# A two-layer perceiver step on one core: transposes of the identity in PE's opening, broadcast rows spread by PE, and new order tables

## The chip, the cores and the metric

The kernel runs on one core of a Trainium2 chip. The metric is the device time in microseconds of one execution; lower is better. The engines are PE (TensorE, matmuls and transposes), DVE (VectorE), ACT (ScalarE), POOL (GpSimd) and SP (SyncE, which here only issues DMAs).

## The reference

All tensors are float32. x has 8 batches of 32 rows of 128; the context has 8 batches of 512 rows of 128. Each step is added to x:

```
x = x + L0_xattn(layernorm(x), ctx, ctx)      # 16 heads of 8, biases on q, k, v and out
x = x + L0_attn(layernorm(x))                 # differential, causal: softmax(A1) - lam * softmax(A2), 16 heads
x = x + L0_ffn(layernorm(x))                  # 8 experts, top 2 of softmax + gate_b, and one shared expert
x = x + L1_xattn(ctx, layernorm(x), mask)     # keys: normalised ctx (g_media, b_media) and latents (g_latent, b_latent)
x = x + L1_attn(layernorm(x))                 # linear: cumulative sums, bias_b + alpha * bias_t
x = x + L1_ffn(layernorm(x))                  # 8 experts of 512, top 2
lam = exp(sum(q1 * k1)) - exp(sum(q2 * k2)) + 0.8      # per head
```

## The kernel before, in words

The 256 rows of x are two tiles t of 128 (four batches each). The program is a set of named blocks, as `prep.b.k`, `scores0.b.g` or `weight.w13T.e`; each engine has a table of block names (PE_ORDER, ACT_ORDER, DVE_ORDER, POOL_ORDER) and works through it in that order. A block in two tables is a piece of work that passes between engines: PE fills a PSUM bank, and ACT or DVE, whichever has the block in its table, copies it out. Seven banks go round as a ring: PE's nth job waits until job n - 7 is copied. One more bank, `acc`, collects attention outputs. Engines wait for each other through semaphores, always in the order of their tables, so a block that waits holds up all behind it.

The order of work: `start` transposes three weights of layer 0 (bank w0T) and the normalised x, and projects q. For each batch b of the context, `prep.b.0` transposes its four 128-row chunks, `prep.b.1` makes k (k0T), `prep.b.2` makes v; `scores0.b.g` is one tile of scores (PE, then maximum on DVE and exponential on ACT), `p0T` transposes the probabilities, `av0` multiplies them with v. Between these stand the `weight` blocks, which transpose weights by PE: w2T (layer 0's second expert weights), w13T, w11T, w12T, wkT; m12 multiplies low-rank weights of layer 1's linear attention. `cstat.b` (DVE) and `cnorm.b.k` (POOL) normalise the context for layer 1; `mask.n` (POOL) turns the mask into numbers. Once per tile: `heads0`, `out0`, `ln`, `xT`, then the differential attention (`dproj`, `dval`, `dscore`, `dsoft`, `dprob`, `daT`, `dpv`, `drms`, `doT`, `dout`), then the expert steps (`gate0`, `best0`, `hid0`, `act0`, `y0`), then layer 1 (`lat`, `q1`, `qk`, `scores1`, `p1T`, `av1`, `out1`, `lin`, `hid1`, `y1`).

Nearly all loads are issued by SP in one fixed list: x, three weights, context 0 to 3, eight rows broadcast to 128 partitions (six rows of 128, gate_b, alpha; semaphore bc_loaded), context 4 and 5, w2 (two DMAs), context 6 and 7, w1 and w3 of layer 0, then some 35 small loads with the mask near the end, and layer 1's weights. ACT issues three rows of biases. `cnorm.0.0` on POOL waits for all eight broadcast loads:

```
                if k == 0:
                    if b == 0:
                        pool.wait_ge(bc_loaded, 16 * 8)
                    pool.wait_ge(cstat_ready, b + 1)
```

`lam_dots` and `lam_end` compute lam on all 128 partitions alike, from four loads that broadcast to 128 partitions.

Of the kernel before, what the change touches and what calls it, by code (L numbers as in the profile page):

```python
# [47 lines left out]
weight.m12.0 scores0.2.0 scores0.2.1 scores0.2.2 scores0.2.3 scores0.3.0 scores0.3.1 scores0.3.2 scores0.3.3
prep.5.1 prep.5.2 prep.6.0 p0T.2.0 weight.w11T.2 weight.w11T.3 av0.1.2 av0.1.3 p0T.2.1 p0T.2.2 weight.w11T.4 p0T.2.3
p0T.3.0 weight.w11T.5 av0.2.0 av0.2.1 av0.2.2 av0.2.3 weight.w13T.8 prep.6.1 prep.6.2 prep.7.0 p0T.3.1 p0T.3.2  # L50
p0T.3.3 scores0.4.0 scores0.4.1 scores0.4.2 scores0.4.3 scores0.5.0 scores0.5.1 scores0.5.2 scores0.5.3 av0.3.0
av0.3.1 av0.3.2 sums0.0 p0T.4.0 p0T.4.1 weight.woT.0 spread0.0 av0.3.3 weight.g.0 p0T.4.2 weight.w11T.6
# [29 lines left out]
prep.5.1 prep.5.2 p0T.2.1 p0T.3.0 weight.w13T.8 prep.6.1 scores0.4.0 scores0.4.1 scores0.4.2 scores0.4.3 scores0.5.0
scores0.5.1 sums0.0 scores0.5.2 scores0.5.3 p0T.4.0 weight.w12T.0 weight.w11T.6 p0T.4.3 prep.7.2 weight.w12T.1
xT.1.0 scores0.6.0 scores0.6.1 scores0.6.2 dproj.0 scores0.6.3 p0T.5.0 p0T.5.1 dsoft.0.0 dsoft.0.1 p0T.6.0 p0T.5.2
p0T.5.3 scores0.7.0 daT.0 scores0.7.1 scores0.7.2 dpv.0 scores0.7.3 p0T.6.3 p0T.7.0 doT.0 weight.w12T.5 p0T.7.1
p0T.7.2 xT.2.0 gate0.0 hid0.0.0 p0T.7.3 sums0.1 hid0.0.1 act0.0.0 hid0.0.2 hid0.0.3 act0.0.1 weight.w12T.6 cwT0.0
# [1616 lines left out]
```

## Time and profile before

| | |
|---|---|
| median of 3 runs | 309.01 us (305.81 to 309.65) |
| the profiled execution, its own time | 304.84 us |
| its span, first to last instruction | 302.6 us |
| mean granted TensorE clock | 0.966 of full speed |
| busy: PE, DVE, ACT, POOL | 90%, 69%, 45%, 32% of the span |

The profile is of one execution. Busy shares are means over stages; a stage's limit is read from the stretch itself. The granted clock has two levels, 1.2 and 2.4 GHz, given as 0.5 and 1.00 of full speed; durations of equal instructions show the level too. On PE each float32 matmul is two instructions in the trace and each transpose one, and instructions overlap, so the time that one adds is read from the start of one group to the start of the next.

### The profile page before, as it was taken

Reading aid. Unit: us, or ns where it says so; the run is one execution under the profiler, and the core shown is the slowest. Engines: PE = TensorE matmul, PEld = TensorE weight load, DVE = VectorE, ACT = ScalarE, POOL = GpSimd, SP = SyncE. Lnnn points to the kernel's source line nnn. Section 1 sums busy time; section 2 is a strip of 40 time slices with the busy share of each in tenths; the row PEclk is TensorE's granted clock in tenths of the full one; section 3 lists DMA queues with packets and bytes.
Section 4 is the critical chain, followed back from the end, with each engine's and each line's share of the span. In section 5 each row is a group of like instructions: output and inputs, shape, how many; then the busy total and the mean of one; then the engine's idle time right before and its main releaser. Section 6 shows DMA issues by size and latency. Waiting matters only on the chain.

```text
span 302.6 us, 5885 instructions
## 1 busy us (share of the span) xinstructions
PE 271.6 (90%) x2036; PEld 197.7 (65%) x2036; DVE 209.7 (69%) x626; ACT 137.3 (45%) x358; POOL 97.2 (32%) x164
## 2 busy tenths in 40 slices
PE   3739998999995998776899999999999999999996
PEld 2524686776673687665665558857775556579995
DVE  4557887769799659978974668985557685316563
ACT  2204736827554555522474348542454255232441
POOL 2078079993400511370043342510054313000000
PEclk9968999999998699977999999999999999999999
DMA  6397496220410100000000000000000000000000
GB/s 188 90 348 233 124 325 177 70 71 0 143 37 0 37 3 0 1 2 0 2 0 0 3 0 3 0 1 2 0 2 0 0 0 2 1 2 1 11 0 9
DMA packets 16796, 14.30 MB, mean 47 GB/s; under 512 B 2344, under 2 KB 14336, under 8 KB 16640
## 3 DMA queue, kind: packets, MB, share of 16 engines
q1 hardware_dynamic: 16762, 13.94, 15.3%
q8 instruction: 16, 0.26, 0.4%
q14 instruction: 12, 0.10, 0.1%
q10 hardware_dynamic: 6, 0.00, 0.0%
HBM read 13.81 MB, written 0.13 MB: 46 GB/s over the span
## 4 chain that ended last, share of the span: by engine, by line
PE 60%; DVE 22%; issue 6%; DMA 3%; ACT 3%; SPq 3%; POOL 2%; POOLq 0%; DVEq 0%; ACTq 0%
PE banks L1272 47%; PE banks L1277 14%; DMA w12T<-in_L_ffn_sw 3%; SPq L460 3%; DVE nmax L983 3%; ACT big L719 2%; DVE stats L866 1%; DVE pT L861 1%; POOL small L550 1%; DVE tmp L1187 1%; DVE x_sb L1176 1%; POOL rstd L550 1%; DVE tmp L1197 1%; DVE kblk L1043 1%; ACT k0T L664 1%
## 5 line engine op out<-in xcount | busy, mean ns | idle before, releaser
L1277 PE MATMUL banks<-ident,big 128*128 128x128 f32 (+1 forms) x288 | 40.5, 275 | 0.0
L1277 PEld LDWEIGHTS banks<-ident,big 128*128 128x128 f32 (+1 forms) x288 | 32.4, 138 | 9.7 <-issue 7.7
L550 POOL TENSOR_TENSOR rstd<-rstd,minus_half 128x1 f32<-128x1 f32 (+2 forms) x21 | 15.6, 745 | 72.0 <-DVE rstd L871 59.9
L719 ACT ACTIVATE big<-big,nmax 128x544 f32<-128x544 f32 x32 | 23.9, 748 | 29.6 <-DVE nmax L1002 29.4
L629 POOL TENSOR_SCALAR big<-big,rinv 128x544 f32<-128x544 f32 x32 | 22.8, 732 | 40.9 <-DVE rinv L978 40.8
L664 ACT ACTIVATE pT<-banks 128x512 f32<-128x512 f32 (+2 forms) x43 | 24.0, 577 | 17.3 <-PE banks L1277 13.2
L1272 PE MATMUL banks<-pT,ctx_sb 128*128 128x512 f32 x64 | 31.6, 593 | 0.0
L719 ACT ACTIVATE big<-banks,nmax 128x512 f32<-128x512 f32 x32 | 21.7, 690 | 21.6 <-DVE nmax L983 21.5
L1002 DVE CUSTOM_DVE_ANT_0 big<-banks,negmask,nlat 128x512 f32<-128x512 f32 x32 | 23.8, 747 | 8.1 <-PE banks L1272 7.4
L861 DVE COPY pT<-banks 128x512 f32<-128x512 f32 (+1 forms) x31 | 20.8, 683 | 6.0 <-PE banks L1277 3.1
L983 DVE TENSOR_REDUCE nmax<-banks 128x1 f32<-128x512 f32 x32 | 19.9, 681 | 3.5 <-PE banks L1272 3.5
L1272 PE MATMUL banks<-xT,w13T 128*128 128x128 f32 x144 | 18.9, 280 | 1.5 <-DVE tmp L1189 0.9
L1272 PEld LDWEIGHTS banks<-xT,w13T 128*128 128x128 f32 x144 | 17.1, 192 | 2.9 <-DVE tmp L1189 1.9
L1272 PE MATMUL banks<-w12T,hid 128*128 128x128 f32 x128 | 17.0, 278 | 0.5 <-DVE hid L1244 0.3
L1272 PE MATMUL banks<-k0T,qblk 32*128 32x512 f32 x64 | 16.2, 669 | 1.1 <-ACT big L719 1.1
L1272 PEld LDWEIGHTS banks<-w12T,hid 128*128 128x128 f32 x128 | 15.4, 192 | 2.5 <-ACT hid L834 1.0
L1272 PE MATMUL banks<-xT,w11T 128*128 128x128 f32 x128 | 17.0, 278 | 0.0
L1272 PEld LDWEIGHTS banks<-xT,w11T 128*128 128x128 f32 x128 | 15.5, 192 | 2.3 <-issue 2.0
L834 ACT ACTIVATE hid<-banks,cols 128x128 f32<-128x128 f32 x40 | 11.5, 368 | 11.5 <-PE banks L1272 11.5
L1272 PE MATMUL banks<-ctxT,k0T 128*128 128x512 f32 x32 | 15.6, 601 | 0.0
L1272 PE MATMUL banks<-ctxT,wraw 128*128 128x512 f32 x32 | 15.6, 595 | 0.0
L550 POOL TENSOR_TENSOR small<-small,minus_half 128x16 f32<-128x16 f32 x2 | 5.8, 2908 | 29.4 <-DVE small L1133 29.4
(251 smaller groups left out, 554.5 us busy)
## 6 DMA issues: line engine op xcount, KB each, us to landing
wraw<-in_L_ffn_w SPq DMA_DIRECT2D x16, 256.0 KB, 3.5
ctx_sb<-in_ctx SPq DMA_DIRECT2D x8, 256.0 KB, 5.2
w11T<-in_L_ffn_w SPq DMA_DIRECT2D x4, 512.0 KB, 6.7
wkv<-in_L_xattn_Wkv SPq DMA_DIRECT2D x1, 1024.0 KB, 5.7
w12T<-in_L_ffn_w SPq DMA_DIRECT2D x1, 512.0 KB, 8.5
w12T<-in_mask_BxS_bk SPq DMA_DIRECT2D x1, 512.0 KB, 4.7
wq<-in_L_xattn_Wq SPq DMA_DIRECT2D x1, 512.0 KB, 6.6
wout<-in_L_xattn_Wout SPq DMA_DIRECT2D x1, 512.0 KB, 7.9
```

The costliest lines, as they stand in the source:

```text
L460: sp.dma_start(dst, src).then_inc(loaded, 16)
L550: return nc.gpsimd.tensor_tensor(dst, src, minus_half[:, 0:src.shape[1]], ALU.pow)
L629: nc.gpsimd.tensor_scalar(t, t, rinv[:, k:k + 1], 1.0, ALU.mult, ALU.mult).then_inc(p_ready, 1)
L664: copied(nc.scalar.activation(dst, src, ACT.Copy), key)
L719: return nc.scalar.activation(dst, src, ACT.Exp, bias=nmax[:, k:k + 1], scale=scale, accum_out=rsum[:, k:k + 1])
L834: ins = nc.scalar.activation(hid[:, e % 2, k, :], bank(key)[:, P * k:P * k + P], ACT.Relu, bias=cols[:, 22 + KH * e + k:23 + KH * e + k])
L861: copied(nc.vector.tensor_copy(dst, src), key)
L866: ins = nc.vector.bn_stats(stats[:, at + i, :], src)
L983: nc.vector.tensor_reduce(nmax[:, k:k + 1], bank(("scores0", b, g)), AX, ALU.max, negate=True).then_inc(s_max, 1)
L1002: copied(nc.vector.tensor_tensor_reduce(out=big[:, (b % 2) * G + g, 0:S], in0=bank(key), in1=negmask[:, b, :], scale=-1.0, scalar=nlat[:, ...
L1272: return nc.tensor.matmul(dst, lhsT, rhs, start=start, stop=stop, tile_position=at)
L1277: return nc.tensor.transpose(dst, src, ident[0:k, 0:k])
```

## The change

PE gets a helper, `warm(n)`, that transposes the identity n times into `acc`, which nothing reads before it is overwritten: 14 times ahead of the wait for the first weights, twice and three times in `start`, four times ahead of the first k0T.

The eight broadcast rows are now read to one partition each, by eight loads on ACT's queue instead of SP's. The new blocks `bcast.0` (512 columns) and `bcast.1` (265 columns) spread them to 128 partitions by matmuls with a row of ones; DVE copies the first, ACT the second. Waits for bc_loaded become waits for these copies; on POOL the wait moves from `cnorm.0.0` to `cnorm.0.1`. lam is computed on one partition, from loads to one partition, and spread by the new block `lam_rows` (PE, DVE).

All four order tables are new. In the opening, PE's w2T blocks go behind the first score blocks, and m12 comes directly after `rows`; on DVE `prep.0.1` goes to ACT and `lam_end` before `out0.0`; on POOL the masks come early.

```
 PE_ORDER = """
-start prep.0.0 prep.0.1 prep.0.2 prep.1.0 weight.w2T.0 weight.w2T.1 prep.1.1 scores0.0.0 scores0.0.1 scores0.0.2
-prep.1.2 prep.2.0 scores0.0.3 scores0.1.0 scores0.1.1 scores0.1.2 scores0.1.3 weight.w13T.0 prep.2.1 prep.2.2
-prep.3.0 p0T.0.0 weight.w13T.1 rows p0T.0.1 av0.0.0 prep.3.1 p0T.0.2 prep.3.2 p0T.0.3 prep.4.0 av0.0.1 av0.0.2
-weight.w13T.2 prep.4.1 weight.w13T.3 p0T.1.0 weight.w13T.4 weight.w13T.5 weight.w13T.6 prep.4.2 weight.wkT.0 p0T.1.1
...
+start prep.0.0 prep.0.1 prep.0.2 prep.1.0 scores0.0.0 prep.1.1 scores0.0.1 bcast.0 scores0.0.2 scores0.0.3 bcast.1
+prep.1.2 prep.2.0 weight.w13T.0 weight.w13T.1 scores0.1.0 scores0.1.1 scores0.1.2 scores0.1.3 p0T.0.0 p0T.0.1
+weight.w13T.2 prep.2.1 p0T.0.2 prep.2.2 weight.w13T.3 prep.3.0 av0.0.0 av0.0.1 av0.0.2 rows weight.m12.0
+weight.w13T.4 p0T.0.3 weight.w13T.5 p0T.1.0 prep.3.1 p0T.1.1 av0.0.3 av0.1.0 av0.1.1 weight.wkT.0 p0T.1.2 prep.3.2
...
 ACT_ORDER = """
-loads start prep.0.0 prep.0.2 prep.1.0 scores0.0.0 scores0.0.1 scores0.0.2 scores0.0.3 prep.2.0 scores0.1.0
-scores0.1.1 weight.w13T.0 scores0.1.2 scores0.1.3 prep.2.2 p0T.0.0 weight.w13T.1 rows prep.3.1 prep.3.2 p0T.0.3
...
+loads start prep.0.0 prep.0.1 prep.1.0 prep.1.1 prep.0.2 scores0.0.0 scores0.0.1 scores0.0.2 scores0.0.3 bcast.1
+prep.1.2 weight.w13T.0 scores0.1.0 scores0.1.1 scores0.1.2 scores0.1.3 p0T.0.0 weight.w13T.2 weight.w13T.3 p0T.0.2
...
 DVE_ORDER = """
-start cstat.0 cstat.1 cstat.2 cstat.3 cstat.4 prep.0.1 heads_q.0 weight.w2T.0 weight.w2T.1 prep.1.1 scores0.0.0
-scores0.0.1 scores0.0.2 heads_q.1 prep.1.2 scores0.0.3 scores0.1.0 scores0.1.1 scores0.1.2 cstat.5 scores0.1.3
-prep.2.1 cstat.6 prep.3.0 p0T.0.1 p0T.0.2 consts weight.w13T.2 prep.4.1 p0T.1.0 cstat.7 weight.w13T.6 weight.wkT.0
...
+start cstat.0 heads_q.0 cstat.1 cstat.2 cstat.3 scores0.0.0 cstat.4 scores0.0.1 scores0.0.2 scores0.0.3 bcast.0
+prep.2.0 cstat.5 scores0.1.0 scores0.1.1 weight.w13T.1 scores0.1.2 scores0.1.3 p0T.0.1 lam_dots cstat.6 prep.2.2
+prep.2.1 weight.w13T.4 weight.m12.0 p0T.1.0 heads_q.1 cstat.7 prep.4.0 weight.w2T.0 p0T.1.3 weight.w13T.6
+weight.w2T.1 prep.4.2 weight.w11T.0 scores0.2.0 scores0.2.1 scores0.2.2 scores0.2.3 scores0.3.0 scores0.3.1
...
 POOL_ORDER = """
-start cnorm.0.0 cnorm.0.1 consts cnorm.0.2 cnorm.1.0 mask.0 cnorm.1.1 cnorm.1.2 cnorm.2.0 cnorm.2.1 mask.1 cnorm.2.2
-cnorm.3.0 cnorm.3.1 cnorm.3.2 cnorm.4.0 mask.2 cnorm.4.1 cnorm.4.2 cnorm.5.0 cnorm.5.1 mask.3 cnorm.5.2 bias ln.1.0
-cnorm.6.0 drms.0 cnorm.6.1 ln.2.0 hid0.0.0 hid0.0.1 hid0.0.2 hid0.0.3 hid0.0.4 hid0.0.5 cnorm.6.2 hid0.0.6 ln.1.1
...
+start cnorm.0.0 consts mask.0 cnorm.0.1 cnorm.0.2 mask.1 cnorm.1.0 cnorm.1.1 mask.2 cnorm.1.2 cnorm.2.0 bias
+cnorm.2.1 cnorm.2.2 cnorm.3.0 cnorm.3.1 cnorm.3.2 cnorm.4.0 cnorm.4.1 mask.3 cnorm.4.2 cnorm.5.0 cnorm.5.1 ln.1.0
+cnorm.5.2 cnorm.6.0 cnorm.6.1 cnorm.6.2 drms.0 cnorm.7.0 ln.2.0 hid0.0.0 hid0.0.1 hid0.0.2 hid0.0.3 ln.1.1 hid0.0.4
...
-CHAIN += [(("lam_end",), ("dprob", 0, 0)), (("rows",), ("heads0", 0)), (("weight", "g", 0), ("lin", 0))]
+CHAIN += [(("lam_end",), ("lam_rows",)), (("lam_rows",), ("dprob", 0, 0)), (("rows",), ("heads0", 0)), (("weight", "g", 0), ("lin", 0))]
...
-            for i, n in enumerate(("L0_xattn_bo", "L1_xattn_bout", "L1_xattn_g_media", "L1_xattn_b_media",
-                                   "L1_xattn_g_latent", "L1_xattn_b_latent")):
-                load(bc[:, i, :], d[n].partition_broadcast(P), bc_loaded)
-            load(gb[:], d["L0_ffn_gate_b"].partition_broadcast(P), bc_loaded)
-            load(alpha[:], d["L1_attn_alpha"].partition_broadcast(P), bc_loaded)
...
-                load(lam_in[:, i, :, :], d["L0_attn_lambda_" + n].partition_broadcast(P), self_loaded)
+                load(lam_in[:, i, :, :], d["L0_attn_lambda_" + n].rearrange("(o h) e -> o h e", o=1), self_loaded)
...
-                pool.wait_ge(bc_loaded, 16 * 8)
+                wait_copied(pool, ("bcast", 0))
...
-                    if b == 0:
-                        pool.wait_ge(bc_loaded, 16 * 8)
...
                 if k == 1:
+                    if b == 0:
+                        wait_copied(pool, ("bcast", 0))
                     step(nc.gpsimd.tensor_tensor(ctx_sb[:, b], ctx_sb[:, b], broadcast(bc[:, 2, :], 1, C), ALU.mult))
...
+                for k, n in enumerate(("L0_xattn_bo", "L1_xattn_bout", "L1_xattn_g_media", "L1_xattn_b_media",
+                                       "L1_xattn_g_latent", "L1_xattn_b_latent")):
+                    load(one_row[:, k, :], d[n].rearrange("(o n) -> o n", o=1), bc_loaded)
+                load(one_row2[:, 0:E], d["L0_ffn_gate_b"].rearrange("(o n) -> o n", o=1), bc_loaded)
+                load(one_row2[:, E:], d["L1_attn_alpha"].rearrange("(o n) -> o n", o=1), bc_loaded)
...
+            def bcast_(k):
+                n = min(512, 6 * D + E + 1 - 512 * k)
+                copy_job(("bcast", k), bcast[:, 512 * k:512 * k + n], bank(("bcast", k))[:, 0:n])
...
-                    dve.wait_ge(bc_loaded, 16 * 8)
+                    wait_copied(dve, ("bcast", 1))
...
-                step(nc.vector.tensor_tensor(lam[:, 2, :], lam[:, 1, :], lam[:, 0, :], ALU.subtract))
-                step(nc.vector.tensor_scalar(lam[:, 2, :], lam[:, 2, :], -0.8, None, ALU.add))
+                step(nc.vector.tensor_tensor(lam[0:1, 2, :], lam[0:1, 1, :], lam[0:1, 0, :], ALU.subtract))
+                nc.vector.tensor_scalar(lam[0:1, 2, :], lam[0:1, 2, :], -0.8, None, ALU.add).then_inc(lam_ready, 1)
...
+            def lam_rows():
+                copy_job(("lam_rows",), lam[:, 1, :], bank(("lam_rows",))[:, 0:16])
+                wait_copied(dve, ("lam_rows",))
...
+            def warm(n):
+                for _ in range(n):
+                    tr(acc[:, 0:P], ident[:])
             def start():
                 pe.wait_ge(ident_ready, 1)
+                warm(14)
                 pe.wait_ge(w0_loaded, 48)
                 for i in range(3):
                     ins = tr(bank("w0T")[:, P * i:P * i + P], w0raw[:, i, :])
                 filled(ins, "w0T")
                 pe.wait_ge(b0_loaded, 48)
                 filled(tr(bank("b0T")[:, 0:3], rows[0:3, :]), "b0T")
+                warm(2)
                 pe.wait_ge(ln_done, 1)
                 key = ("xT", 0, 0)
                 wait_bank_free(pe, key)
                 for t in range(NT):
                     ins = tr(bank(key)[:, P * t:P * t + P], xln[:, t, :])
                 filled(ins, key)
+                warm(3)
                 wait_copied(pe, key)
                 wait_bank_free(pe, "q0T")
                 filled(mm(bank("q0T")[:, 0:T], w0T[:, 0, :], xT[:]), "q0T")
+            def bcast_(k):
+                key = ("bcast", k)
+                pe.wait_ge(bc_loaded, 16 * 8)
+                wait_bank_free(pe, key)
+                src = one_row.rearrange("o k n -> o (k n)")[:, 512 * k:min(512 * k + 512, 6 * D)]
+                ins = mm(bank(key)[:, 0:src.shape[1]], ident[0:1, 0:1].to_broadcast([1, P]), src)
+                if k:
+                    ins = mm(bank(key)[:, 2 * D:2 * D + E + 1], ident[0:1, 0:1].to_broadcast([1, P]), one_row2)
+                filled(ins, key)
+            def lam_rows():
+                pe.wait_ge(lam_ready, 1)
+                wait_bank_free(pe, ("lam_rows",))
+                filled(mm(bank(("lam_rows",))[:, 0:16], ident[0:1, 0:1].to_broadcast([1, P]), lam[0:1, 2, :]), ("lam_rows",))
...
                 if k == 1:
+                    if b == 0:
+                        warm(4)
                     wait_copied(pe, ("ctxT", b))
                     wait_bank_free(pe, key)
```

## Rows read from the trace of the kernel before

**Rows 1.** Stretches: us from:to, length, busy us (instructions) per engine, granted PE clock, DMA share, GB/s.
```profile
4.20:8.00 3.80, 3.22 (x11) 2.15 (x12) 3.12 (x18) 1.14 (x4) 0.48 (x1) 1.00 0.92 308
8.00:14.00 6.00, 5.24 (x17) 3.41 (x15) 3.40 (x26) 1.50 (x4) 0.00 (x0) 1.00 0.29 53
14.00:20.00 6.00, 0.03 (x1) 0.06 (x1) 2.74 (x12) 0.56 (x1) 3.13 (x7) 0.80 0.99 321
20.00:25.00 5.00, 5.00 (x16) 2.55 (x16) 2.16 (x4) 0.00 (x0) 4.38 (x14) 0.56 1.10 349
25.00:90.00 65.00, 61.36 (x606) 45.63 (x604) 53.75 (x124) 39.03 (x98) 38.16 (x59) 1.00 0.42 125
90.00:150.00 60.00, 47.72 (x444) 37.73 (x445) 49.12 (x140) 25.95 (x69) 15.08 (x23) 0.89 0.02 6
150.00:280.00 130.00, 129.44 (x785) 87.58 (x784) 83.19 (x256) 59.39 (x154) 33.98 (x51) 1.00 0.00 1
```

**Rows 2.** Waits of the first 30 us: total us, times, longest.
```profile
POOL rstd L550 <- DMA alpha<-in_L_attn_alpha: 11.9, 1, 11.9
...
PE banks L1277 <- DMA w12T<-in_L_ffn_sw: 6.0, 1, 6.0
...
PE banks L1277 <- DMA w12T<-in_L_xattn_Wv: 4.3, 1, 4.3
```

**Rows 3.** Order of time, first 36 us, POOL's identity and PE: start, us, engine, line, operation.
```profile
1.23 0.29 POOL L559 TENSOR_SCALAR_AFFINE_SELECT ident<-ident 128x128 f32<-128x128 f32 x1 [0.24 <-POOL ident L558]
...
7.55 1.06 PE L1277 MATMUL banks<-ident,ctx_sb 128*128 128x128 f32 x4
...
9.30 2.07 PE L1272 MATMUL banks<-ctxT,w0T 128*128 128x512 f32 x2 [0.69 <-ACT ctxT L664]
...
19.97 1.94 PE L1277 MATMUL banks<-ident,w12T 128*128 128x128 f32 x8 [6.04 <-DMA w12T<-in_L_ffn_sw]
...
25.03 1.16 PE L1272 MATMUL banks<-w0T,ctxT 128*128 128x128 f32 x8
...
26.56 2.59 PE L1272 MATMUL banks<-k0T,qblk 32*128 32x512 f32 x10
...
30.53 1.10 PE L1272 MATMUL banks<-ctxT,w0T 128*128 128x512 f32 x2 [0.79 <-ACT ctxT L664]
...
31.46 1.05 PE L1272 MATMUL banks<-w0T,ctxT 128*128 128x128 f32 x8
...
32.35 0.60 PE L1277 MATMUL banks<-ident,ctx_sb 128*128 128x128 f32 x4
...
33.89 0.83 PE L1277 MATMUL banks<-ident,w12T 54*128 54x54 f32 x4
```

**Rows 4.** Order of time, first 36 us: DMAs issued on ACT's and SP's queue.
```profile
1.58 0.26 ACTq L667 DMA_DIRECT2D w12T<-in_L_xattn_bv  x1
...
7.95 0.43 SPq L460 DMA_DIRECT2D alpha<-in_L_attn_alpha  x1
...
20.62 1.50 SPq L460 DMA_DIRECT2D w12T<-in_L_xattn_Wo  x1
...
34.08 0.43 SPq L460 DMA_DIRECT2D uu<-in_L_attn_U_t  x1
```

**Rows 5.** DMA issues, last load of the lin group: count, KB, us to landing.
```profile
uu<-in_L_attn_U_t SPq DMA_DIRECT2D x1, 16.0 KB, 3.2
```

**Rows 6.** Order of time on DVE: statistics, a maximum, the scalings of lam_end.
```profile
30.80 0.86 DVE L866 BATCH_NORM_STATS2 stats<-ctx_sb 128x6 f32<-128x128 f32 x4
...
32.25 0.68 DVE L983 TENSOR_REDUCE nmax<-banks 128x1 f32<-128x512 f32 x1
...
85.42 0.48 DVE L1080 TENSOR_SCALAR wso<-wso,cols 128x128 f32<-128x128 f32 x2
```

**Rows 7.** Order of time on POOL from 15 us: first mask, first ln.
```profile
39.43 1.21 POOL L620 TENSOR_SCALAR negmask<-w12T 128x512 bf16<-128x512 uint8 x2 [9.63 <-DMA w12T<-in_mask_BxS_bk]
...
79.06 1.54 POOL L550 TENSOR_TENSOR rstd<-rstd,minus_half 128x1 f32<-128x1 f32 x2 [8.09 <-DVE rstd L871]
```

More of the change, by code:

```diff
@@ L48 @@
[L48 to L52, printed above, removed]
@@ new lines @@
+weight.w11T.3 weight.w13T.8 av0.2.0 av0.2.1 av0.2.2 av0.2.3 weight.w11T.4 p0T.3.0 p0T.3.1 weight.w11T.5 p0T.3.2
+prep.6.1 prep.6.2 p0T.3.3 prep.7.0 scores0.4.0 scores0.4.1 scores0.4.2 scores0.4.3 scores0.5.0 scores0.5.1
+scores0.5.2 scores0.5.3 av0.3.0 sums0.0 weight.w11T.6 p0T.4.0 p0T.4.1 av0.3.1 av0.3.2 spread0.0 av0.3.3
+weight.w11T.7 weight.w12T.0 prep.7.1 weight.woT.0 out0.0 p0T.4.2 p0T.4.3 weight.w12T.1 prep.7.2 av0.4.0 av0.4.1
+xT.1.0 scores0.6.0 scores0.6.1 scores0.6.2 scores0.6.3 dproj.0 dval.0 weight.w12T.2 dscore.0 lam_rows p0T.5.0
@@ L82 @@
[L82 to L86, printed above, removed]
@@ new lines @@
+scores0.3.2 weight.w11T.2 scores0.3.3 weight.w11T.1 consts p0T.2.3 prep.6.0 prep.5.2 weight.w2T.2 p0T.3.0 p0T.3.2
+prep.6.2 prep.6.1 scores0.4.0 scores0.4.1 scores0.4.2 scores0.4.3 sums0.0 scores0.5.0 scores0.5.1 scores0.5.2
+scores0.5.3 p0T.4.1 p0T.4.0 spread0.0 heads0.0 lam_end out0.0 p0T.4.2 ln.1.0 xT.1.0 weight.woT.0 prep.7.2
+scores0.6.0 scores0.6.1 scores0.6.2 scores0.6.3 dproj.0 dval.0 weight.w12T.2 dsoft.0.0 dsoft.0.1 lam_rows dprob.0.0
+dprob.0.1 p0T.6.1 scores0.7.0 scores0.7.1 scores0.7.2 p0T.6.2 drms.0 scores0.7.3 sums0.1 doT.0 p0T.7.2 weight.w12T.4
@@ L185, in jobs_of @@
         return ["rowsT", "bias0T", "w0oT"]
+    if kind in ("bcast", "lam_rows"):
+        return [(kind, *a)]
     if kind == "prep":
@@ L343, in build @@
         odT = qdT
-        lam_in = view(hid, 0, 4, 16, 8)
+        bc = view(bcast, 0, 6, D)
+        gb = view(bcast, 6 * D, E)
+        alpha = view(bcast, 6 * D + E, 1)
+        lam_in = view(hid, 0, 4, 16, 8, parts=1)
+        one_row = view(tmp, 0, 6, D, parts=1)
+        one_row2 = view(hid, 4 * 16 * 8, E + 1, parts=1)
         scan = view(tmp, 0, 3, P, parts=65)
@@ L836, in hid1 @@
                 copied(ins, key)
-            parts = {"start": start, "loads": loads, "rows": rows_, "prep": prep, "weight": weight, "scores0": scores0, "scores1": scores1, "p0T": p0T,
+            parts = {"start": start, "loads": loads, "rows": rows_, "bcast": bcast_, "prep": prep, "weight": weight, "scores0": scores0, "scores1": scores1, "p0T": p0T,
                      "sums0": lambda t: copy_job(("sums0", t), rT, bank(("sums0", t))[0:16, 0:P]), "lam_dots": lam_dots, "p1T": p1T, "yT": yT_, "xT": xT_, "dproj": dproj, "dsoft": dsoft,
@@ L1672, in b1 @@
                 project(("b1", t), 1, lambda k: cwT[0:E, :], lambda k: b2y[:])
[L1674 removed]
+            parts = {"start": start, "rows": rows_, "bcast": bcast_, "prep": prep, "weight": weight, "scores0": scores0, "p0T": p0T, "sums0": sums0, "spread0": spread0, "lam_rows": lam_rows, "av0": av0, "out0": out0, "xT": xT_,
                      "dproj": dproj, "dval": dval, "dscore": dscore, "daT": daT, "dpv": dpv, "doT": doT, "dout": dout,
```

147 lines of the change are left out of this document (75 added, 72 removed).

## Prediction

> **What bounds the kernel now.** The page comes first: PE is at work in 90% of the span (the table above). A share says little when stages differ, so the second view is the table of stretches [rows 1]. From 150 to 280 us PE works 129.44 of 130 us, from 25 to 90 us 61.36 of 65; from 90 to 150 only 47.72 of 60, with DVE at 49.12; and from 14 to 20 it works 0.03 of 6. So there are three kinds of time: an opening in which PE waits, two stretches bound by PE, and one in between that hangs on a chain through DVE. What is done earlier at 25 us should end earlier, if the middle passes it on.
>
> The third view, the waits of the first 30 us, says what the opening waits for [rows 2]: PE 6.0 us for the second DMA of the w2 block (in_L_ffn_sw), POOL 11.9 us for alpha, the last broadcast row. The stretches show why both are late: from 8 to 14 us the DMA engines move 53 GB/s, against 308 before and 321 and 349 after [rows 1]. The reads in flight there are the eight broadcasts, of which SP issues the last at 7.95 [rows 4].
>
> The fourth view, the order of time, shows the clock [rows 3]. Four transposes take 1.06 us at 7.55 and 0.60 at 32.35; the pair of 512-column matmuls of a k0T takes 2.07 at 9.30 and 1.10 at 30.53. The slow ones are at the level of 1.2 GHz, the fast ones at 2.4. The granted clock says 1.00 until 14 us, so that column isn't to be trusted there; it says 0.56 from 20 to 25 [rows 1], while PE works without a pause. PE is thus at half rate in all that these rows show of the first 20 us.
>
> **The change, part by part.** *Warm transposes.* 14 stand before the wait for w0, 2 and 3 in the waits for xln and xT, 4 ahead of the first k0T. At the low level one costs 0.22 us (eight in 1.94, four in 1.06 [rows 3]). POOL has the identity at 1.52, so the 14 end at 4.6 to 4.8; w0 lands at 4.3, which is what PE waits for now [rows 2]. They cost some 0.5 us there. The other nine go where PE waits for a copy or for xln, and q0T is quicker if the clock is up. I take the first k0T at 9.3, as before, with bounds of 8.6 (q0T at twice the speed) and 11.3 (nine more at 0.22, all in the way).
>
> Do they lift the clock? No row shows what transposes alone do to it: before the stretch that reads 1.00 [rows 1] PE had done eight transposes from 19.97 and then matmuls [rows 3]. By the Trainium skill ("TensorE: Matmul & The Clock Gate", Part 4: PE-mode transpose) a transpose does not count as work for the clock as a matmul does. By that, these 23 would change nothing before k0T; the rival below prices it.
>
> *The order of PE.* The two w2T blocks that met the late DMA go behind the attention of batch 0. I compare the orders at one block, the v0 of batch 1, at 25.03 before [rows 3]. At the high level: a k0T 0.93 (30.53 to 31.46), a v0 0.89 (31.46 to 32.35), four transposes 0.60, a score tile 0.52 (five in 2.59). From 9.3 the new order has two k0T, one v0, four transposes, four scores and two row-spreading matmuls: 1.86 + 0.89 + 0.60 + 2.08 + 1.04 = 6.5, so 15.8. That is 9.2 earlier, less 1.2 for the w2T still to be done: **PE's lead is 8.0**. The spreading matmul (one row, up to 512 columns) isn't in the trace; it lies between a score tile, 0.52, and a k0T, 0.93; I take the tile, which contracts over few rows too. DVE copies it in about 0.7, which counts below.
>
> *The DMAs.* The eight broadcasts leave SP and come back as eight single rows on ACT. From 4.2 us on the engines move 1.17 MB by 8 us, 0.32 by 14, 1.93 by 20 and 0.74 by 22.12, when SP has issued Wo, the last of the large group [rows 1, 4]: 4.16 MB, of which the broadcasts were 0.39. The other 3.77 at 335 GB/s (between 321 and 349) are through at 15.4: SP is **6.7 ahead**. The lower end is 5.0 (the six slow microseconds less 0.32 MB at 321), the upper 7.1 (at 349, from 4.2). Then SP goes on at one issue in some 0.45 us as before; the four lambda loads, now to one partition, save up to 0.2 each, as the single rows on ACT cost 0.26 against 0.43. That makes **7.5**, with ends of 5.0 and 7.9.
>
> *ACT's queue.* Eight more issues at 0.26 [rows 4] hold ACT 2.1 us longer; its first copy, of w0T, can't start before the 14 transposes and three more, at 5.3. Nothing, then. At twice that price each, that copy and all of PE behind it come 2 us late.
>
> *New waits.* PE waits for the rows at the first spreading, near 12.7, with scores and v0 queued behind it. They are issued by 4 us; the cover is 8 us, and if it's gone each microsecond counts. The block m12 now stands right after "rows", with av, k0T and w13T queued behind: it waits for ten loads, the last issued at 34.08 and landing 3.2 later [rows 4, 5]. That was 37.3 and becomes 29.8. PE gets there near 30: the end of "rows", 34.7, less 8.0, plus four blocks of 0.60 and three of av, some 0.9, which now come before it. So m12 ties PE to the loads, and of the leads, 8.0 and 7.5, the smaller goes on.
>
> *DVE.* Up to the k0T of batch 2 it has, from about 8.3: six statistics at 1.45 (30.80 to 32.25), eight maxima and six copies at up to 0.68, a lambda block and a qblk, some 1.6 [rows 6]: 19.8, so 28.1, ahead of PE's 30. It isn't the bound.
>
> *POOL.* The masks come second now, and cnorm queues behind them, ln.1.0 at last. The mask landed at 39.43 and now at 31.9. From there POOL had 31.5 us of work (to 70.97, 8.09 before 79.06 [rows 7]); it now has some 5 more, three pieces of batch 0 and 1 that it used to do in the wait. 68.4, and ln.1.0 is asked for at 79.06 - 7.5 = 71.6. Hidden, with 3 us to spare.
>
> *The lambda end.* lam_end, whose scalings alone are 0.48 [rows 6], leaves DVE's chain for a place where DVE waits for PE; lam_rows brings a copy of 16 columns and a p0T copy now stands ahead of ln.1.0, at most 0.68. I count zero, within 1; PE's one-row matmul lies under dsoft.
>
> **The sum.** A lead of 7.5 at 30 us, carried through 25 to 90 (PE), 90 to 150 (a chain that starts that much earlier) and 150 to 280 (PE): the profiled execution, 302.6 of span and 304.84 of time, becomes 295.1 and 297.3. It lies 4.2 below the median of the runs, 309.01, so the median becomes **301.5**.
>
> **Rivals.** *The transposes do not lift the clock.* Then PE goes on at half rate from 9.3 until matmuls lift it: two k0T, a v0, transposes and a score take 7.8 instead of 3.9, PE's lead is 8.0 - 3.9 = 4.1, and the time **304.9**. For it: no row shows the contrary. Against it: PE is busy almost without a gap from 1.5 on.
>
> *The middle keeps half of the lead.* From 90 to 150 no engine is saturated, the granted clock averages 0.89, and the order tables differ in nearly every line; a mask later than 35 would make ln.1.0 late here too. Half of 7.5 gone: **305.3**.
>
> *More than the lead.* If most of the 4.2 us by which ordinary runs exceed the profiled one arise in the opening, they go as well: 3 of them and a lead of 7.9 give **298.1**. For it: the opening hangs on DMA. Nothing shows where the runs differ.
>
> *Slower.* From 150 to 280 PE has 0.56 us of idle time in 130 [rows 1]; a new order can only add to it. PE takes its blocks in order, and one set ahead of its copy stalls all behind it. Each per cent of stalls costs 1.3 us: above 5.8% the lead is gone, and at 10.5% the kernel is 2% slower, **315.2**. Against it: layer 1's blocks keep their sequence (scores, transposes, av) in both tables.
>
> **How the numbers follow.** Forecast 301.5, chance 0.55, its own range 298.5 to 304; more than the lead 0.15; no lift 0.10; half kept 0.13; slower 0.07. Down to 295.5 takes in the upper ends and all of the runs' 4.2; up to 307 takes in both smaller gains with ACT's 2 us on one. 2%, about what a measurement of this kernel can tell from no change, is 302.8 here: the case of 0.15 and four fifths of the forecast lie below, 0.59; slower 0.06; the rest 0.35.
>
> **What would show it.** In the new profile: PE at work from 1.5 us on; four context transposes in 0.6, not 1.06, before the first k0T near 9.3; no DMA rate under 250 GB/s between 5 and 14 us; v0 of batch 1 near 15.8; m12 near 30 after a short wait for its loads; the mask at 32; the stretch without idle time starting near 143, not 150. I'm wrong if the DMA rate stays low without the broadcasts, if m12 waits for long, or if the lead is there at 40 and gone at 143.

## The result, and the profile after

The changed kernel takes 297.71 us (median of 4 runs, 297.49 to 300.02); the kernel before took 307.41 in the same measurement (median of 4 runs, 305.72 to 309.65). The comparisons leave out executions in a slower state (10 of 42 later ones of the kernel before, at a mean granted clock of 0.934 to 0.950, took 309 to 311 us; the others, at 0.944 to 0.972, took 304 to 309), and the median of 309.01 from which the forecast was made is as long as those. So compared, the ratio is 0.9757, with an interval of 0.9718 to 0.9796: faster, by 2.4%, about 7.5 us. The forecast, 301.5 of 309.01, was the same ratio, 0.976; the time itself came out 3.8 us lower. The profiled execution was forecast at 297.3 and took 297.70 after 304.84, with a span of 296.0 after 302.6: in the two profiles the change is worth 6.6 us of span.

The table of stretches of the changed kernel, beside [rows 1] (busy time of PE, PEld, DVE, ACT, POOL, then the granted clock, the DMA share and GB/s):

```profile
8.00:14.00 6.00, 5.75 (x28) 3.15 (x29) 5.37 (x32) 2.63 (x5) 5.25 (x16) 1.00 1.09 352
14.00:20.00 6.00, 5.47 (x39) 3.57 (x34) 5.90 (x23) 4.80 (x13) 0.65 (x4) 1.00 1.02 320
20.00:25.00 5.00, 4.41 (x31) 3.01 (x27) 4.93 (x17) 3.58 (x11) 0.00 (x0) 1.00 0.47 133
30.00:35.00 5.00, 3.21 (x40) 2.01 (x38) 4.72 (x15) 2.29 (x5) 4.08 (x4) 1.00 0.89 337
...
90.00:150.00 60.00, 48.69 (x457) 39.84 (x458) 49.16 (x146) 28.94 (x79) 13.94 (x24) 0.91 0.02 5
150.00:280.00 130.00, 128.63 (x805) 89.20 (x804) 79.90 (x245) 57.57 (x156) 32.88 (x49) 1.00 0.01 2
```

From 8 to 14 us the DMA engines move 352 GB/s, not 53, and from 14 to 20 PE works 5.47 us, not 0.03. PE's order of time, beside [rows 3]:

```profile
6.08 0.63 PE L1298 MATMUL banks<-ident,xln 128*128 128x128 f32 x2
...
7.18 0.70 PE L1293 MATMUL banks<-xT,w0T 128*128 128x256 f32 x2
7.72 0.60 PE L1298 MATMUL banks<-ident,ctx_sb 128*128 128x128 f32 x4
...
9.01 1.12 PE L1293 MATMUL banks<-ctxT,w0T 128*128 128x512 f32 x2 [0.25 <-ACT ctxT L666]
...
15.88 1.16 PE L1293 MATMUL banks<-w0T,ctxT 128*128 128x128 f32 x8
...
28.39 0.63 PE L1293 MATMUL banks<-lowr,w12T 128*128 128x64 f32 x4 [0.34 <-DMA uu<-in_L_attn_U_t]
...
34.86 0.63 PE L1298 MATMUL banks<-ident,wkv 128*128 128x128 f32 x4 [1.62 <-DMA wkv<-in_L_xattn_Wkv]
...
42.42 1.99 PE L1293 MATMUL banks<-k0T,qblk 32*128 32x512 f32 x14
...
74.86 0.33 PE L1298 MATMUL banks<-ident,xln 128*128 128x128 f32 x1 [1.15 <-DVE xln L885]
```

The context transposes take 0.60 us where they took 1.06, the k0T at 9.01 takes 1.12 where it took 2.07, and the v0 of batch 1 starts at 15.88, not 25.03. Then PE waits for loads twice: 0.34 for m12's, 1.62 for wkv. SP's issues of these, beside [rows 4], and the mask on POOL, beside [rows 7]:

```profile
12.71 1.50 SPq L467 DMA_DIRECT2D w12T<-in_L_xattn_Wo  x1
...
26.59 0.43 SPq L467 DMA_DIRECT2D uu<-in_L_attn_U_t  x1
...
28.52 0.35 SPq L467 DMA_DIRECT2D wkv<-in_L_xattn_Wkv  x1
```

```profile
30.84 1.21 POOL L622 TENSOR_SCALAR negmask<-w12T 128x512 bf16<-128x512 uint8 x2 [16.12 <-DMA w12T<-in_mask_BxS_bk]
```

The chain of waits says the same: in the opening it runs over SP's issues until wkv lands, and only then over PE.

```profile
26.59 0.43 SPq L467
27.06 0.43 SPq L467
27.54 0.34 SPq L467
28.52 6.20 DMA wkv<-in_L_xattn_Wkv
34.86 1.06 PE banks L1298 x8
```

How far the changed kernel is ahead at the same block, from the two orders of time (starts on PE, us):

| block | before | after | ahead |
|---|---|---|---|
| v0 of batch 1 | 25.03 | 15.88 | 9.2 |
| first score of batch 2 | 50.01 | 42.42 | 7.6 |
| first score of batch 4 | 66.11 | 59.44 | 6.7 |
| xT.1.0 | 80.06 | 74.86 | 5.2 |
| daT.0 | 96.72 | 91.26 | 5.5 |
| gate0.0 | 110.17 | 103.31 | 6.9 |
| lat.0 | 138.96 | 131.02 | 7.9 |
| end | 302.6 | 296.0 | 6.6 |

At each of these blocks the two orders have done nearly the same work: they differ by at most two weight blocks of some 0.44 us each, which the change does later, by the row-spreading blocks, which only the change has, and by one attention block at the first line and three at daT.0.

### The profile page after: what moved, and what is told of

Same layout as the page of the kernel before. It is cut to its first block, busy times and chain, and to the rows that moved or that the text cites. A ratio compares the mean times of both kernels' runs of the same rounds, so it can differ in the third digit from the quotient of the medians.

```text
span 296.0 us, 5954 instructions
## 1 busy us (share of the span) xinstructions
PE 269.1 (91%) x2067; PEld 198.1 (67%) x2067; DVE 208.0 (70%) x617; ACT 141.9 (48%) x370; POOL 97.4 (33%) x164
## 4 chain that ended last, share of the span: by engine, by line
PE 59%; DVE 16%; SPq 9%; issue 6%; ACT 5%; DMA 2%; POOL 2%; DVEq 0%; ACTq 0%; POOLq 0%
PE banks L1293 47%; PE banks L1298 12%; SPq L467 9%; ACT big L730 3%; DMA wkv<-in_L_xattn_Wkv 2%; DVE x_sb L1196 2%; DVE tmp L1207 1%; DVE tmp L1217 1%; POOL big L631 1%; DVE xln L885 1%; POOL rstd L552 1%; DVE nmax L998 1%; DVE kblk L1058 1%; ACT k0T L666 1%; DVE tmp L1211 1%
## 5 line engine op out<-in xcount | busy, mean ns | idle before, releaser
L1298 PE MATMUL banks<-ident,big 128*128 128x128 f32 (+1 forms) x288 | 39.9, 276 | 0.9 <-DVE sc L1123 0.6
L666 ACT ACTIVATE pT<-banks 128x512 f32<-128x512 f32 (+2 forms) x48 | 26.5, 578 | 19.1 <-PE banks L1298 17.6
L872 DVE COPY pT<-banks 128x512 f32<-128x512 f32 (+1 forms) x26 | 17.5, 684 | 8.2 <-PE banks L1298 7.7
L845 ACT ACTIVATE hid<-banks,cols 128x128 f32<-128x128 f32 x44 | 12.5, 368 | 11.6 <-PE banks L1293 11.6
L1293 PE MATMUL banks<-k0T,qblk 32*128 32x512 f32 x64 | 14.7, 629 | 2.5 <-ACT big L730 1.6
L1293 PEld LDWEIGHTS banks<-pT,ctx_sb 128*128 128x128 f32 x64 | 11.0, 191 | 8.4 <-issue 8.1
L641 POOL TENSOR_SCALAR tmp<-tmp 128x128 f32<-128x128 f32 x18 | 6.1, 337 | 30.2 <-DVE tmp L1209 30.0
```

The lines of the kernel that those rows point to most:

```text
L641: nc.gpsimd.tensor_scalar(tmp[:, k % 2, 1, :], tmp[:, k % 2, 1, :], 7.0, -7.0, ALU.min, ALU.max).then_inc(l_ready, 1)
L666: copied(nc.scalar.activation(dst, src, ACT.Copy), key)
L845: ins = nc.scalar.activation(hid[:, e % 2, k, :], bank(key)[:, P * k:P * k + P], ACT.Relu, bias=cols[:, 22 + KH * e + k:23 + KH * e + k])
L872: copied(nc.vector.tensor_copy(dst, src), key)
L1293: return nc.tensor.matmul(dst, lhsT, rhs, start=start, stop=stop, tile_position=at)
L1298: return nc.tensor.transpose(dst, src, ident[0:k, 0:k])
```

## The experiments

**The transposes away.** All four calls of warm(n) are taken out; nothing else is changed. The first of the four:

```
             def start():
                 pe.wait_ge(ident_ready, 1)
-                warm(14)
                 pe.wait_ge(w0_loaded, 48)
```

> The changed kernel without the 23 transposes of the identity; the rows on one partition and the order tables stay. My theory (the lead is the DMAs' and the new order's): TensorE runs the first 20 us at its low level, the four context transposes before the first k0T take 1.06 us again and not 0.60, the first k0T starts near 9 still, and PE loses some 3 to 4 us up to the v0 of batch 1 (near 19 to 20, not 15.9). Part of that is absorbed where PE waits for loads anyway (m12, and the wkv load at 33 us), so the kernel is 1 to 3 us slower than the changed one: about 299 to 301 us. Rival (the clock lift is the gain): nearly all of the 7 us go, 304 us or more. Second rival (the transposes are worth nothing): within 0.5 us of 297.7.

It took 298.35 us (297.88 to 298.80), ratio 0.9783 [0.9738, 0.9829]: no difference from the change that can be measured. PE's order of time in this run:

```profile
7.62 1.06 PE L1298 MATMUL banks<-ident,ctx_sb 128*128 128x128 f32 x4
...
12.94 0.95 PE L1298 MATMUL banks<-ident,ctx_sb 128*128 128x128 f32 x4
...
18.31 1.16 PE L1293 MATMUL banks<-w0T,ctxT 128*128 128x128 f32 x8
...
29.58 0.56 PE L1293 MATMUL banks<-lowr,w12T 128*128 128x64 f32 x4
...
35.03 0.63 PE L1298 MATMUL banks<-ident,wkv 128*128 128x128 f32 x4 [0.66 <-DMA wkv<-in_L_xattn_Wkv]
...
42.59 1.99 PE L1293 MATMUL banks<-k0T,qblk 32*128 32x512 f32 x14
```

The clock lift is real, 1.06 against 0.60, and is worth 2.4 us at the v0 of batch 1 (18.31 against 15.88). Then it melts: at m12 it is 1.2 us (29.58 against 28.39), behind the wait for wkv 0.2. My theory had the mechanism right and its remainder too large (1 to 3 us expected, none found). The rival that the lift is the gain is out.

**The slow reads back.** The eight broadcast reads stand in SP's list again, beside the reads to one partition.

```
+            for i, n in enumerate(("L0_xattn_bo", "L1_xattn_bout", "L1_xattn_g_media", "L1_xattn_b_media",
+                                   "L1_xattn_g_latent", "L1_xattn_b_latent")):
+                load(spare[:, D * i:D * i + D], d[n].partition_broadcast(P), spare_loaded)
+            load(spare[:, 6 * D:6 * D + E], d["L0_ffn_gate_b"].partition_broadcast(P), spare_loaded)
+            load(spare[:, 6 * D + E:], d["L1_attn_alpha"].partition_broadcast(P), spare_loaded)
             load_ctx(4)
```

> The changed kernel, with the eight 128-partition broadcast reads put back in SP's old place as well, into space that nothing reads (ACT waits for them at the xT.1 copies, SP at the end). Nothing else is changed, and the fast rows are still there. My theory (the slow reads hold up the loads behind them): the DMA rate between 8 and 14 us is near 50 GB/s again, Wo is issued near 21 us and not 14, m12 starts near 36 and not 28.4, and 5 to 7 us of the 7.5 are lost: 303 to 305 us. Rival (the gain is PE's order and clock, the loads were hidden): PE's order doesn't ask for those loads before 28 us, and the time stays within 1 us of 297.7.

It took 305.95 us (305.29 to 309.19), ratio 1.0046 [1.0011, 1.0080]: with new order tables, transposes and fast rows in place, the whole gain is gone, a little more than I expected. Stretches, an issue of SP and PE's order of time:

```profile
8.00:14.00 6.00, 5.75 (x27) 2.63 (x24) 5.25 (x32) 2.63 (x5) 5.25 (x16) 1.00 0.29 51
14.00:20.00 6.00, 2.74 (x21) 2.10 (x18) 3.10 (x13) 1.89 (x6) 0.56 (x4) 0.91 0.96 317
20.00:25.00 5.00, 0.30 (x2) 0.33 (x3) 2.78 (x13) 1.90 (x6) 0.00 (x0) 0.50 1.10 349
```

```profile
20.25 1.50 SPq L469 DMA_DIRECT2D w12T<-in_L_xattn_Wo  x1
```

```profile
15.35 1.16 PE L1302 MATMUL banks<-w0T,ctxT 128*128 128x128 f32 x8
...
24.70 1.94 PE L1307 MATMUL banks<-ident,w11T 128*128 128x128 f32 x8 [7.75 <-DMA w12T<-in_L_ffn_sw]
...
36.47 0.63 PE L1302 MATMUL banks<-lowr,w12T 128*128 128x64 f32 x4
...
51.02 1.99 PE L1302 MATMUL banks<-k0T,qblk 32*128 32x512 f32 x14
```

PE is as far ahead as in the change at the v0 of batch 1 (15.35), and then stands 7.75 us for the first w13T weights. Wo is issued 7.5 us later than in the change, the first score of batch 2 starts 8.6 later. The new order's own lead buys nothing while the loads are late. The rival (the loads were hidden) is out.

**Only the transposes, in the kernel before.** The same four calls, ahead of the same waits.

> The kernel before, with the transposes of the identity alone, in the same four places. My theory: the clock is high by 7 us (the four context transposes 0.60 us, not 1.06), but PE meets the late w2 load all the same, stands still from near 13 to 19.5 us, and the clock is low again after that; the time is within 1 us of the kernel before. Rival (the clock lift is worth the gain by itself): 3 us or more faster than the kernel before.

306.67 us (305.35 to 309.29), ratio 1.0052 [1.0010, 1.0095]: no gain. PE meets the late w2 earlier and waits longer, 8.62 us where the kernel before waits 6.0 [rows 2], and comes back at the low level (a k0T in 1.91):

```profile
10.58 0.60 PE L1277 MATMUL banks<-ident,ctx_sb 128*128 128x128 f32 x4
19.81 1.94 PE L1277 MATMUL banks<-ident,w12T 128*128 128x128 f32 x8 [8.62 <-DMA w12T<-in_L_ffn_sw]
21.54 1.91 PE L1272 MATMUL banks<-ctxT,w0T 128*128 128x512 f32 x2
```

**The old order with the new loads,** with and without the transposes. The tables are those of before; the new blocks are put in:

```
 PE_ORDER = """
 start prep.0.0 prep.0.1 prep.0.2 prep.1.0 weight.w2T.0 weight.w2T.1
+bcast.0 bcast.1
 prep.1.1 scores0.0.0 ...
```

> The changed kernel with the four order tables of before; the three new blocks are put in behind w2T (bcast) and dscore (lam_rows). It has the single-partition row loads and the warm transposes. My theory (the DMAs give the lead, and the order only keeps PE from meeting them): without the broadcasts in SP's queue the second w2 load lands near 10 us, so the w2T blocks no longer stall 6 us, and most of the gain comes with the old order: 299 to 302 us. Rival (the new order is what gives the gain): 304 us or more, with PE waiting at w2T or behind it as before. Either way the loads of SP run as early as in the changed kernel, Wo near 14 us.

> Of the change only the single-partition rows and their spreading: the order tables of before, no transposes of the identity. My theory, after the runs so far: the loads give nearly all of the gain and the transposes nothing that lasts, so it is like the old order with the transposes, within 1 us of it, 300 to 302 us. Rival: with PE at its low level in the opening and no slack in the old order, 303 to 305 us.

With the transposes it took 301.39 us (299.00 to 303.33), ratio 0.9899 [0.9835, 0.9963]; without, 303.08 (297.13 to 305.62), 0.9784 [0.9695, 0.9873], too scattered to rank the two. The opening is clear. With the transposes, in the old order:

```profile
12.00 1.06 PE L1222 MATMUL banks<-ident,w12T 128*128 128x128 f32 x8 [1.13 <-DMA w12T<-in_L_ffn_sw]
...
16.72 1.16 PE L1217 MATMUL banks<-w0T,ctxT 128*128 128x128 f32 x8
...
42.72 2.02 PE L1217 MATMUL banks<-k0T,qblk 32*128 32x512 f32 x14
```

The wait for w2 is 1.13 us, not 6.0, without any reordering, and the first score of batch 2 starts at 42.72: 0.3 us behind the change's first profile and 1.3 ahead of its second (44.05, below), with two weight blocks more done by then (w11T.1 and w2T.2). So once the loads are quick, these rows show no gain of the new PE order in the opening. Without the transposes that score starts at 45.60, 2.9 us later; that is one profile, of an execution of 304.78 us, and whether the old order would need the transposes isn't shown. Between 42 us and the end the old order loses 0.7 us more in the profiled execution (span 297.0), and its other three runs took longer than that one (299.0). In its trace PE works without a pause at the low level in two stretches, the first of which is at the high level in the change. The old order first, in both stretches, then the change:

```profile
64.00:66.00 2.00, 2.00 (x10) 1.82 (x10) 1.02 (x2) 2.00 (x8) 0.00 (x0) 0.50 0.04 8
...
92.00:94.00 2.00, 2.00 (x18) 0.49 (x21) 1.19 (x3) 1.81 (x5) 0.00 (x0) 0.50 0.04 8
```

```profile
64.00:66.00 2.00, 2.00 (x28) 1.31 (x25) 1.60 (x4) 2.00 (x8) 1.89 (x5) 1.00 0.19 49
```

So what the new tables add, some 1.4% by the two ratios (0.9899 and 0.9757), comes after the opening, if it is there in general: in the same measurement as the old order, the change without its transposes took 297.88 to 298.80 us, the old order 299.00 to 303.33; the old order without the transposes is too scattered to confirm it. That it is the clock is argued, not shown. For it: the old order's mean granted clocks are 0.955 to 0.966, those of the change's ten executions 0.966 to 0.989, and at 0.966 both take about the same, 299.00 and 301.72 against 299.5 and 300.94. Which block of the tables does it was not tried.

**What makes the reads slow.** Two kernels go with the slow reads. One puts back only gate_b and alpha. The other reads as many bytes in as many pieces, but from different rows of memory:

```
-                load(spare[:, D * i:D * i + D], d[n].partition_broadcast(P), spare_loaded)
+            for i in range(6):
+                load(spare[:, D * i:D * i + D], d["ctx_1024"][i].rearrange("(p c) d -> p c d", c=C)[:, 0, :], spare_loaded)
```

> The changed kernel with only the two shortest of the eight 128-partition reads put back in SP's queue, gate_b (32 bytes to each partition) and alpha (4 bytes), into space that nothing reads. If such a read costs by its pieces, one for each partition, two of eight cost a quarter of the six slow microseconds: Wo is issued 1.2 to 2 us later than in the changed kernel, and the kernel is 1 to 2 us slower than it, near 299.5. If it costs by its bytes (4.6 KB of 398), Wo is as early as before and the time is unchanged.

> The slow reads of the earlier run with one difference: the six reads of 64 KB take 128 different rows of the context, 512 bytes to each partition, where the broadcasts give the same 512 bytes of memory to all partitions; gate_b and alpha are broadcast as there. Nothing reads the data. Bytes, pieces and places in the queue are equal. If it is the one source that makes broadcasts slow, 0.39 MB at 335 GB/s cost 1.2 us and the issues some: the DMA rate between 8 and 14 us stays over 250 GB/s, Wo is issued near 15, and the kernel takes 299 to 301 us. If pieces of 512 bytes or their number are what is slow, it is as with the broadcasts: 50 GB/s, Wo near 20, 305 to 306 us.

The two short reads: 300.58 us (299.80 to 301.23) where the change took 298.95 in the same measurement; intervals 0.9734 to 0.9860 and 0.9692 to 0.9804 overlap. Wo is issued at 13.74, within what the change itself shows (12.71 in one profile, 13.85 in the other). So by this one profile they cost at most about 1 us, not a quarter of the 7.5; the time doesn't decide.

The reads from different rows: 302.76 us (301.53 to 304.73), ratio 0.9885 [0.9829, 0.9942]: between the two theories. Landing times of reads of equal size, in us at the end of the line, first from different rows, then the first and last of the six broadcasts:

```profile
sc<-in_ctx SPq DMA_DIRECT2D x6, 64.0 KB, 2.6
```

```profile
sc<-in_L_xattn_bo SPq DMA_DIRECT2D x1, 64.0 KB, 3.4
...
sc<-in_L_xattn_b_latent SPq DMA_DIRECT2D x1, 64.0 KB, 6.0
```

With different rows Wo is issued at 15.77, and the DMA rate from 8 to 14 us is 210 GB/s, against 20.25 and 51 with the broadcasts. Of the 7.5 us by which the broadcasts delay Wo against the change, 4.5 come from all partitions reading the same bytes (20.25 to 15.77), and 3 (12.71 to 15.77; 1.9 from the change's other profile) from the eight issues, 3.8 us on SP from 4.71 to 8.52, the bytes, and the two short reads, which are broadcasts here too. I had named one cause; there are two.

**Further along.** Two small edits follow from the profile after: wkT.0 behind p0T.1.2, prep.3.2 and prep.4.0 on PE (and behind p0T.1.2 on ACT), so that PE doesn't stand for wkv; and cnorm.5.2 ahead of ln.1.0 on POOL, each also with the other. A further kernel loads wkv earlier instead. The change was run beside the first two.

```
-p0T.1.1 av0.0.3 av0.1.0 av0.1.1 weight.wkT.0 p0T.1.2 prep.3.2 prep.4.0 weight.wkT.1
+p0T.1.1 av0.0.3 av0.1.0 av0.1.1 p0T.1.2 prep.3.2 prep.4.0 weight.wkT.0 weight.wkT.1
...
-cnorm.4.2 cnorm.5.0 cnorm.5.1 ln.1.0 cnorm.5.2 cnorm.6.0
+cnorm.4.2 cnorm.5.0 cnorm.5.1 cnorm.5.2 ln.1.0 cnorm.6.0
```

> The changed kernel once more, as the measure for the two edits beside it: 297.5 to 300 us.

> The changed kernel with the block wkT.0 moved behind the k0T of batch 3 and the context transposes of batch 4 on PE (and on ACT behind the copy of p0T.1.2), so that PE no longer stands 1.6 us at 33 us for the wkv load with work behind it that is ready. My theory (after the change PE's opening is still tied to the loads, now by this one): the first score of batch 2 starts up to 1.6 us earlier than 42.4, and the kernel is 0.5 to 1.6 us faster than the changed one. Rival (what bounds from 30 to 75 us is the chain of DVE and ACT copies): within 0.5 us of it.

> The changed kernel with cnorm.5.2 ahead of ln.1.0 in POOL's table; POOL stands idle for 5.6 us there, so the piece costs it nothing. In the changed kernel DVE's xln instruction ahead of xT.1.0 took 1.28 us, where it takes 0.35 elsewhere, while POOL ran this very piece. My theory (POOL's tensor_tensor holds DVE's instruction up): xln takes 0.35, xT.1.0 starts 0.9 us earlier, and as the chain through DVE sets the end from there, the kernel is 0.5 to 1 us faster. Rival (the long record has another cause, or PE absorbs it): xln stays near 1.28, or the time stays within 0.3 us.

> The changed kernel with wkT.0 later and cnorm.5.2 ahead of ln.1.0. If both gains add: 1.6 and 0.9 us under the changed kernel, near 295.5. If the first is lost again between xT.1.0 and daT.0, where TensorE's granted clock fell in its own run (0.63 from 76 to 80 us), it equals the second alone: near 297.

> The changed kernel with cnorm.5.2 ahead of ln.1.0, and the wkv load on SP moved from behind the mask to ahead of the low-rank loads, in a stretch where the DMA engines move 130 GB/s of more than 300. My theory: wkT.0 no longer waits, m12 starts up to 0.5 us later; the first score of batch 2 comes 1 us earlier and the kernel is near 296. Rival: the megabyte delays the small loads behind it, m12 waits for them by 2 us or more, and nothing is gained: 297.5 or more.

| kernel | median us | runs | ratio | score of batch 2 | xT.1.0 | span |
|---|---|---|---|---|---|---|
| the change again | 298.95 | 297.14 to 300.94 | 0.9748 [0.9692, 0.9804] | 44.05 | 76.49 | 297.5 |
| wkT.0 later | 298.02 | 295.79 to 299.63 | 0.9711 [0.9652, 0.9770] | 40.84 | 73.28 | 296.1 |
| cnorm.5.2 first | 297.45 | 295.86 to 298.18 | 0.9697 [0.9648, 0.9746] | 41.60 | 73.10 | 294.6 |
| both | 296.49 | 295.19 to 297.52 | 0.9698 [0.9651, 0.9745] | 40.96 | 72.42 | 293.6 |
| wkv loaded earlier, cnorm.5.2 first | 298.28 | 296.77 to 298.70 | 0.9736 [0.9691, 0.9781] | 43.93 | 75.38 | 296.5 |

The intervals overlap; the traces tell more. From the score to xT.1.0 the change takes 32.44 us in both profiles, wkT.0 later too, and with cnorm.5.2 first 31.50 and 31.46: 0.94 less, as expected. The DVE instruction ahead of xT.1.0 and POOL's pieces around it, in the change:

```profile
73.54 1.27 DVE L885 TENSOR_SCALAR xln<-x_sb,mv,rstd 128x128 f32<-128x128 f32 x1 [0.73 <-POOL rstd L552]
```

```profile
72.95 0.55 POOL L552 TENSOR_TENSOR rstd<-rstd,minus_half 128x1 f32<-128x1 f32 x1 [5.58 <-DVE rstd L882]
73.46 1.26 POOL L616 TENSOR_TENSOR ctx_sb<-ctx_sb,bcast 128x512 f32<-128x512 f32 x1
```

and with cnorm.5.2 first:

```profile
72.69 0.35 DVE L880 TENSOR_SCALAR xln<-x_sb,mv,rstd 128x128 f32<-128x128 f32 x1 [0.68 <-POOL rstd L547]
```

```profile
72.10 1.54 POOL L547 TENSOR_TENSOR rstd<-rstd,minus_half 128x1 f32<-128x1 f32 x2 [3.40 <-DVE rstd L877]
```

(The second of these two POOL pieces is of 128x4 and runs 1.01 us from 72.6: xln is not held up by it.)

wkT.0 later starts the score 1.6 us earlier than the change's first profile, also as expected, but alone it ends where that profile does (span 296.1 and 296.0): after a thinner stretch (PE 2.38 of 4 us, where the change has 2.85) the granted clock fell.

```profile
72.00:76.00 4.00, 2.38 (x22) 1.32 (x15) 3.32 (x6) 1.87 (x4) 3.82 (x7) 0.94 0.14 49
76.00:80.00 4.00, 4.00 (x17) 3.34 (x15) 3.26 (x5) 2.55 (x9) 2.78 (x3) 0.63 0.02 4
```

With both edits the clock stays at 1.00 there, and in the profiles the two gains add, 296.0 to 293.6 of span. In the times that isn't shown: the six runs end at 297.52 where the ten of the change begin at 297.14 and have 298.49 as their median, but the ratio, 0.9698, is that of cnorm.5.2 first alone, 0.9697. The two edits together have the shortest span and median, and nothing tells them apart from the second alone.

Loading wkv earlier gains nothing that the time shows beyond cnorm.5.2 first, as the rival said (297.5 or more). PE no longer waits for wkv, but m12 waits 1.35 us for U_t. That this comes from the megabyte ahead of U_t isn't shown, for in the change's second profile, with wkv in its old place, m12 waits as long. First the earlier wkv, then the change's second profile:

```profile
29.88 0.63 PE L1288 MATMUL banks<-lowr,w12T 128*128 128x64 f32 x4 [1.35 <-DMA uu<-in_L_attn_U_t]
```

```profile
29.67 0.63 PE L1293 MATMUL banks<-lowr,w12T 128*128 128x64 f32 x4 [1.65 <-DMA uu<-in_L_attn_U_t]
```

## Why the prediction was right

**The bound and the mechanism.** Right: the loads of SP, held up by the broadcasts, were the limit of the opening; taking them out gives the lead, and putting them back takes it away. SP was forecast 7.5 ahead at U_t, and is: 26.59 after 34.08. At Wo it is 7.9 ahead (14.21 after 22.12, both at the end of the issue), above my upper end of 7.1, and 6.8 in the change's second profile.

**PE's order.** The v0 of batch 1 was forecast at 15.8 and came at 15.88. Its lead of 8.0, however, wasn't a second condition that the loads had to share: with quick loads the old order arrives at 42.72 by itself. I had costed the reordering as if the 6 us wait for w2 would otherwise stay; faster loads shorten it to 1.13.

**The transposes.** Right that they lift the clock, first k0T at 9.01 for 9.3. The rule that the forecast cited from the Trainium skill ("TensorE: Matmul & The Clock Gate", Part 4: PE-mode transpose), that transposes don't count as work for the clock, doesn't agree with the trace: 0.60 against 1.06 us after transposes and the two matmuls of q0T alone. The rival "no lift" gave it 3.9 us and 304.9; without the transposes it is 2.4 at batch 1, because PE comes to the high level without them too, during the context transposes at 12.94 (0.95 us, and 0.60 for the next four), and zero in the end, because wkv's transposes wait for the load in both cases.

**m12 and what comes late next.** m12 near 30 after a short wait: it came at 28.39 after 0.34 (at 29.67 after 1.65 in the second profile); U_t landed 1.7 us after its issue, for which I had taken the 3.2 of the kernel before. The wait for wkv behind it, 1.62 us, I hadn't named.

**POOL.** The mask landed at 30.84 (31.9 forecast), POOL was ready at 67.4 (68.4) and ln.1.0 asked for it at 72.95 (71.6), after 5.58 us of idle time: hidden, as forecast. What I missed is the piece behind ln.1.0: cnorm.5.2 now coincides with DVE's xln, 0.94 us.

**The middle.** The lead falls from 7.6 to 5.2 by xT.1.0 and is 7.9 again at lat.0. The rival "half kept" looked for the loss between 90 and 150 us; there the lead grew, and the loss came before it, so it had both stretch and outcome wrong. I had the lead carried through unchanged; that this loss and this gain nearly cancel is luck, and neither is explained. From 140 to 150 us PE works 10.00 of 10 us: the stretch without idle time starts near 140, 143 forecast. 6.6 arrive at the end; 7.5 were forecast.

**The sum.** The profiled execution: 297.3 forecast, 297.70 measured. The step that was mis-sized is the last, the 4.2 us by which I raised it to the median. The ordinary runs of the change lie at its profile (297.49 to 300.02), so the term is near 0 for them; 301.5 is too high by 3.8 for that. "More than the lead" gave 298.1 and came nearest in time, but placed those microseconds in the opening's DMAs. No run shows that: the longer executions of the kernel before have a lower mean granted clock, though at 0.950 alone they took 306.3 to 309.5, and where in them the time goes is open.

**Luck in the sum.** The ratio came out as forecast, but not by the forecast's terms alone. I had the whole gain from the opening, and nothing from the tables behind it. The old order with the quick loads is as early at 42 us and keeps 1.0% in its four runs, not 2.4%; as far as those runs show, the rest is the tables', after the opening. And the tables give nothing by themselves: with the slow reads back the gain is gone.

**Slower.** From 150 to 280 us PE has 1.37 us of idle time, 0.56 before: 0.8 us of the 13.7 that this rival needed.

## What to carry to other kernels

When a queue issues in order, price a slow transfer by what it delays behind it, not by who waits for its data: here nobody needed the broadcast rows before POOL did, and they held up the weights by 7.5 us. Two leads that meet in one wait don't add, and removing the cause of a wait can make the reordering around it worth nothing there; test each alone. An idle engine's spare time is a place to put work that would otherwise collide with a neighbour.

## What the runs showed of the hardware

Transposes alone, of 128x128 in float32, bring TensorE to its high level: after 14 of the identity from 1.58 us on and eleven more of all kinds behind them, a q0T takes 0.70 us at 7.18, where without the transposes of the identity it takes 1.22 at 6.61.

A DVE tensor_scalar of 128x128 takes 1.27 us beside a POOL tensor_tensor of 128x512 that starts 0.07 to 0.08 us earlier, and ends within 0.1 us of it; it did so in all seven profiles that had the two together. In those with cnorm.5.2 moved it takes 0.35, beside a POOL tensor_tensor of 128x4 that runs 1.01 us. The Trainium skill ("SBUF — State Buffer", Who interferes with whom) has DVE and GpSimd share a pair of ports that one holds for a whole instruction. The trace agrees for the 128x512, with 0.9 us of waiting; the 128x4 holds up nothing, so that not every POOL tensor_tensor does this.

Six reads in a row of the same 512 bytes into 128 partitions land in 3.4 to 6.0 us where six of 128 different rows of the same size take 2.6 (their median), and the DMA engines' rate from 8 to 14 us is 51 GB/s, not 210; why the one source is slow was not found out.
